# Masked attention: TensorE's blocks of one iteration in another order

### What does this kernel compute?

```python
q_prime, q_ls = _sb_features(q, proj, is_query=True)     # exp(log_feat - max) + 1e-4, M = 24
k_prime, k_ls = _sb_features(k, proj, is_query=False)
kv = jnp.cumsum(k_prime[..., :, :, None] * v[..., :, None, :], axis=-3)
global_out = jnp.einsum('bhlm,bhlmd->bhld', q_prime, kv)
mask = _local_mask(l)                                    # keep j <= i and j >= i - 128, else -10000
g_scores = jnp.einsum('bhmd,bhnd->bhmn', q_prime, k_prime) * SCALE + mask
l_scores = jnp.einsum('bhmd,bhnd->bhmn', q, k) * SCALE + mask
...
local_score = jax.nn.softmax(l_scores - log_norm, axis=-1) - global_qk * g_prime_scale
out = jnp.einsum('bhmn,bhnd->bhmd', local_score, v) + global_out * g_prime_scale
```

### What was edited?

In the masked attention the turn of the keys of group i stands ahead of iteration i (from i = 2) and no longer in iteration i - 1, followed by the turn of the queries of g. `scores_q` and `scores_k` can issue masks and scores apart: the mask of the first key scores comes right behind the feature turns, and the first key scores right behind the second query scores. The second key scores come ahead of the second feature block. ScalarE's copies are put in the same order.

```diff
+                if masked and 2 <= i < NG:
+                    out += [("K", i, "act")]
                 if has_g:
-                    out += [("F", g, "dve"), ("QT", g, "act")] if masked else [("QT", g, "dve")]
-                if masked and has_o and not has_g:
-                    out += [("O", o, "act")]
+                    out += [("QT", g, "act" if masked else "dve")]
+                if masked and has_g:
+                    out += [("F", g, "dve")]
...
-                    def scores_q(g, q):
+                    def scores_q(g, q, parts=("mask", "scores")):
...
-                    def scores_k(g, k):
-
-                        if k == 0:
-                            pe.wait_ge(*read(use_no["QT", g]))
+                    def scores_k(g, k, parts=("mask", "scores")):
+
...
-                        if masked:
+                        if masked and "mask" in parts:
                             n = P * k
...
+                        if "scores" not in parts:
+                            return
+                        if k == 0:
+                            pe.wait_ge(*read(use_no["QT", g]))
...
+                        if 2 <= i < NG:
+                            rows_T("K", i)
+                        if has_g:
+                            rows_T("QT", g)
                         if has_i:
                             scores_q(i, 0)
                         if has_g:
                             features_T(g)
-                            rows_T("QT", g)
+                            scores_k(g, 0, ("mask",))
                         if has_i:
                             scores_q(i, 1)
                         if has_g:
-                            scores_k(g, 0)
+                            scores_k(g, 0, ("scores",))
                             features(g, (0, 1))
                         if i + 1 < NG:
                             rows_T("Q", i + 1)
                         if has_o:
                             sums_T(o)
                         if has_g:
+                            scores_k(g, 1)
                             features(g, (2, 3))
-                            scores_k(g, 1)
-                        if i + 1 < NG:
-                            rows_T("K", i + 1)
                         if i in (1, 2):
                             key_max_T(("KM", "KB")[i - 1], 1)
                         if has_g:
                             sums(g, 0)
                             sums(g, 1)
...
+                            if 2 <= i < NG:
+                                copy_T(act, "K", i)
                             if has_g:
+                                copy_T(act, "QT", g)
                                 features_high(g)
-                                copy_T(act, "QT", g)
                                 exps(g, 0)
...
-                            if i + 1 < NG:
-                                copy_T(act, "K", i + 1)
```

More of the change, by code:

```diff
@@ L1167, in turn_T @@
                     return out
+                if masked and 2 <= i < NG:
+                    out += [("K", i, "act")]
                 if has_g:
-                    out += [("F", g, "dve"), ("QT", g, "act")] if masked else [("QT", g, "dve")]
-                if masked and has_o and not has_g:
-                    out += [("O", o, "act")]
+                    out += [("QT", g, "act" if masked else "dve")]
+                if masked and has_g:
+                    out += [("F", g, "dve")]
                 if i + 1 < NG:
                     out += [("Q", i + 1, "act")]
-                if masked and has_g and has_o:
+                if masked and has_o:
                     out += [("O", o, "act")]
-                if i + 1 < NG:
+                if i + 1 < NG and (i == 0 or not masked):
                     out += [("K", i + 1, "act")]
@@ L1312, in sg_bank @@
                         return ps[:, SGB[n], :]
-                    def scores_q(g, q):
+                    def scores_q(g, q, parts=("mask", "scores")):
                         banks = [sg_bank(("S", g, q, a)).rearrange("p (j n) -> p j n", n=L) for a in range(2)]
-                        if q == 0:
-                            pe.wait_ge(*read(use_no["Q", g]))
-                            pe.wait_ge(*read(use_no["K", g]))
-                        if masked:
+                        if masked and "mask" in parts:
                             if g == 0 and q == 0:
@@ L1328, in scores_q @@
                                           start=True, stop=False, skip_group_check=True)
+                        if "scores" not in parts:
+                            return
+                        if q == 0:
+                            pe.wait_ge(*read(use_no["Q", g]))
+                            pe.wait_ge(*read(use_no["K", g]))
                         for p in range(2):
```

### What does the profiler show before the change?

How to read it: one execution, slowest core, us unless ns; L and a number is a source line. 1 busy time by engine, 2 the same in 40 slices (tenths; PEclk the granted TensorE clock), 3 DMA queues, 4 the chain that set the end, 5 groups by cost and what they waited for, 6 DMA issues and landing times. The chain is left out here.

```text
span 752.1 us, 16729 instructions
## 1 busy us (share of the span) xinstructions
PE 679.6 (90%) x6918; PEld 425.7 (57%) x6918; DVE 508.1 (68%) x949; ACT 449.4 (60%) x656; POOL 93.0 (12%) x164
## 2 busy tenths in 40 slices
PE   5877999999999999999999998899995679769994
PEld 3543455555555555556555446676663545458883
DVE  5688798977788878898899004847663667662223
ACT  2532687787877887877878985535544246532222
POOL 1203310012120033100006200200000100020000
PEclk9987799999999999999999999959997869968998
DMA  8788045456335643564361000060000070000000
GB/s 291 142 129 148 17 66 67 54 72 85 50 46 77 85 59 39 75 86 65 47 125 3 1 2 1 1 224 16 1 2 1 1 223 1 12 5 1 1 1 29
DMA packets 23875, 44.15 MB, mean 59 GB/s; under 512 B 8824, under 2 KB 17272, under 8 KB 20916
## 3 DMA queue, kind: packets, MB, share of 16 engines
q1 hardware_dynamic: 22840, 42.30, 31.4%
q10 hardware_dynamic: 960, 0.79, 0.4%
HBM read 17.13 MB, written 0.52 MB: 23 GB/s over the span
## 5 line engine op out<-in xcount | busy, mean ns | idle before, releaser
L662 DVE TENSOR_REDUCE mx<-ps 128x1 f32<-128x512 f32 x448 | 282.7, 686 | 51.9 <-PE ps L774 51.2
L596 ACT ACTIVATE PT<-ps 128x1024 f32<-128x1024 f32 x256 | 259.7, 1024 | 60.1 <-PE ps L792 59.6
L808 PE MATMUL ps<-PT,Vg 128*32 128x256 f32 x2048 | 160.7, 392 | 0.9 <-issue 0.7
L774 PE MATMUL ps<-stack,QSx 48*128 48x512 f32 x512 | 137.4, 507 | 5.4 <-DVE mx L668 4.2
L792 PE MATMUL ps<-QTx,stack 50*128 50x256 f32 x1024 | 113.6, 288 | 4.8 <-ACT QTx L617 2.5
L792 PEld LDWEIGHTS ps<-QTx,stack 50*128 50x128 f32 x1024 | 104.2, 189 | 21.6 <-ACT PT L596 8.3
L774 PEld LDWEIGHTS ps<-stack,QSx 48*128 48x128 f32 x512 | 55.1, 189 | 107.8 <-DVE mx L662 57.8
L808 PEld LDWEIGHTS ps<-PT,Vg 128*32 128x32 f32 x2048 | 42.4, 108 | 36.6 <-ACT PT L596 2.2
L1529 ACT ACTIVATE PT<-ps 128x1024 f32<-128x1024 f32 x32 | 32.8, 1025 | 31.8 <-PE ps L1357 31.6
L1583 DVE TENSOR_REDUCE Qg<-ps 128x2 f32<-128x512 f32 x64 | 41.1, 684 | 13.8 <-PE ps L1333 13.3
L668 DVE TENSOR_REDUCE mx<-ps 128x2 f32<-128x1024 f32 x32 | 37.4, 1219 | 4.0 <-PE ps L774 4.0
(11 more groups left out here) (284 smaller groups left out, 813.9 us busy)
## 6 DMA issues: line engine op xcount, KB each, us to landing
stack<-kpt SPq DMA_DIRECT2D x180, 128.0 KB, 4.6
ctxn<-in_ctx_dram SPq DMA_DIRECT2D x8, 512.0 KB, 10.9
ctxT<-in_L_ffn_w_dram SPq DMA_DIRECT2D x8, 512.0 KB, 7.3
big<-in_L_ffn_w_dram SPq DMA_DIRECT2D x8, 512.0 KB, 7.5
stack<-kpt SPq DMA_DIRECT2D x20, 64.0 KB, 2.7
kpt<-in_L_attn_Wqkv_w_dram SPq DMA_DIRECT2D x1, 768.0 KB, 4.8
X<-in_x_dram SPq DMA_DIRECT2D x1, 512.0 KB, 4.3
out_dram<-X SPq DMA_DIRECT2D x2, 256.0 KB, 2.1
```

What stands on the lines that cost most here:

```text
L596: act.activation(PTs[s % 4], ST[s % 2], ACT.Exp, scale=SCALE).then_inc(s_probs, 1)
L662: dve.tensor_reduce(mx[:, g % 2, u % 8, u // 8:u // 8 + 1], max_bank(n), AX.X, ALU.max).then_inc(s_max_reduced, 1)
L774: pe.matmul(max_bank(n), QSx[t, g % 2, r // 2, :], stack[t, g % 2, r // 4, 512 * c:512 * c + 512], start=True, stop=True).then_inc(s_max_s ...
L808: mm = pe.matmul(ACC[32 * j:32 * j + 32, 0:L], Vg[:, g % 2, v0:v0 + 32], PTs[s % 4][:, L * j:L * j + L], start=(t == 0), stop=(t == SPG - 1))
```

### How fast was the old version?

| what | value |
|---|---|
| median of 3 runs | 752.79 us (751.13 to 753.37) |
| profiled execution | 753.79 us, span 752.1 us |
| TensorE matmul busy | 679.6 us, 90% of the span |
| VectorE busy | 508.1 us, 68% |
| ScalarE busy | 449.4 us, 60% |

### Did it help?

The kernel now needs 2.0% more time.

The changed kernel takes 767.42 us (median of four runs, 765.66 to 769.23) against 751.96 us of the kernel before beside it: ratio 1.0196, 95% interval 1.0160 to 1.0232, about 15 us slower (12.0 to 17.4 us by the interval). TensorE's matmuls are busy for 682.2 us of a span of 767.4 us, 89%; VectorE 507.6 us, ScalarE 450.7 us.

A forecast was written before the change was run, and what follows sets the result against it. TensorE bounds the masked stage. Per iteration 1.2 + 0.45 - 0.36, about 1.3 us; seven give 9 us, the shorter last one 0.8, the clock about 1: 11 us slower, 764 us, range 757 to 772.

The forecast's parts named there:

- The wait ahead of the value sums: Masked iteration, ahead of the value sums: TensorE waits about 1.2 us for VectorE's masked products of heads 2 and 3.
- The wait ahead of the first feature block: Masked iteration, ahead of the first feature block: TensorE waits 0.45 us for a bank freed by VectorE's first maximum.
- The changes of shape: TensorE in a masked iteration: thirteen changes of tile shape become nine, about 0.09 us each, gaining 0.36 us.
- The clock: Masked stage: TensorE's clock falls in the new idle stretches, costing about 1 us in all.

### Why was the prediction right in direction and size, and where its terms were off?

**Main cause.** The new order makes TensorE, which had no idle time in a masked iteration, wait for VectorE, above all ahead of the value sums: an iteration grows from 9.34 to 10.89 us at full clock. The seven distances between the eight starts of value sums make this at most 10.9 us of the 14 to 15 us that were measured; with the iteration ahead of the first start, which has the two waits too (0.60 and 1.21 us), it is at most 12.4 us (8 x 1.55; the first and the last iterations are not full ones). The rest goes with TensorE's clock: with the longer wait filled by matmuls that compute nothing, the clock rose (0.938 to 0.940 over the execution in four timings, 0.922 to 0.930 in the eight of the changed kernel) and about 8 us came back, while the iteration stayed at 10.9 us. A table of the runs, each against the kernel before on its chip (767.42 us changed; 766.93 us repeated):

| what was run | iteration at full clock, us | 7 x excess over 9.34 | measured excess, us (ratio - 1 times the time before) | clock, first to last value sums |
|---|---|---|---|---|
| kernel before | 9.34 | 0 | 0 | 0.96 |
| joined scores alone | 9.66 | 2.2 | 2.0 (its interval includes 0) | 1.00 |
| changed, key turn and feature block put back | 9.73 | 2.7 | 3.3 | 0.91 |
| changed, feature block alone put back | 10.24 | 6.3 | 6.4 | 0.95 |
| changed, two products cut to a third | 10.35 | 7.1 | 6.9 | 0.95 |
| changed, wait filled with matmuls | 10.89 | 10.9 | 6.0 | 1.00 |
| changed (two timings) | 10.89 | 10.9 | 14.7, 14.0 | 0.90, 0.94 |

Four altered kernels follow the iteration within 0.6 us (1.2 us if eight are counted). The last two rows have the same iteration, and differ by 8 us in the direction of their clock. The clock of the table is that of one profiled execution each and does not order the rows by itself: the third row has 0.91 and follows its iteration all the same.

**The wait ahead of the value sums: right.** The prediction was that with features directly ahead of the sums, the masked products of heads 2 and 3 (1.02 us) are no longer covered, and TensorE waits about 1.2 us. It waits 1.16 us. With the products cut to a third of their columns, from 1.02 to 0.49 us, the wait fell to 0.62 us; with the second key scores back between features and sums it fell to 0.40 us and the time to 759.63 us. The profile named ScalarE's exponential as the releaser, but that had been done for 0.91 us, and with the key scores put back the sums began while it was still running.

**The wait ahead of the first feature block: mechanism right, size off.** Put at 0.45 us, for the query turn that had gone from there; it is 0.61 us. What it missed: saved changes of shape at the joined scores lie ahead of the same wait. The maximum that frees the bank ended 3.14 us after the start of the first query scores in both kernels (530.50 + 0.68 - 528.04 and 544.61 + 0.68 - 542.15), while TensorE's own way from there to the features fell from 3.33 us (531.37 - 528.04) to 2.62 us (545.38 - 542.15 - 0.61). Of these 0.71 us, 0.45 are the query turn and about 0.26 the saved changes; 0.10 us were slack behind the maximum, and 0.61 us are the wait. VectorE frees the bank at its own time, so TensorE merely comes earlier and waits longer. No run put the query turn alone back, so this split is worked out and not shown. With the joined scores alone, TensorE's own work shrank by 0.27 us, but the second query scores came later, VectorE lost 0.32 us, and the iteration grew to 9.66 us.

**The changes of shape: size right in the work, not in the time.** Four at about 0.09 us were to give 0.36 us; TensorE's busy time in an iteration fell by 9.34 - 8.99 = 0.35 us. Those at the joined scores only lengthened the wait behind them. The Trainium skill, "TensorEngine Tiling (Array Packing)", Key Properties, says that a change of tiling mode drains TensorE; the trace agrees as far as these 0.35 us for four changes.

**A wait left out.** Idle time is 10.89 - 8.99 = 1.90 us, and 1.16 + 0.61 account for 1.77 us. The other 0.13 us lie mainly between the first query mask and its scores, which now wait for ScalarE's copy of the key turn that stands just ahead: 0.51 us from mask to scores in the changed kernel, 0.31 us with the key turn put back.

**The clock: the step that failed.** The prediction gave it 1 us, a size that no run shows. Against the 12.4 us that all eight iterations can make at most, the changed kernel lost about 2 us more; the intervals of its two timings reach down to 12.0 and 11.2 us, so this alone would not settle it. What does is that filling the 1.16 us wait with matmuls, with the iteration unchanged, brought the time from 14 to 15 us over the kernel before to 6 us over it. In that run the clock was 1.00 from the first to the last value sums; in two profiles of the changed kernel 0.90 and 0.94, and there the stretch took 79.96 and 76.98 us instead of 73.45 us, and the stretch behind it 183.57 and 182.10 us instead of 178.48 us. Not all of the 8 us is a loss by the change: the kernel before, at 0.96, loses some to the clock too. The forecast of 764 us, 757 to 772, held because the main wait was sized rightly, this missing term was of a few microseconds, and the range had room for a lower clock.

**What stays open.** Behind the masked iterations the changed kernel took 183.57 and 182.10 us in its two profiles, the other six profiles 178.5 to 180.2 us. It fits a clock that is lower there (0.82 and 0.83 against 0.84 to 0.86), but nothing shows what links these later matmuls, the same in every kernel, to the order of the masked ones. Nor is it shown why a fall comes in one iteration and not in the next of equal work. The kernel before falls too, at 563 us, behind 0.37 us of idle time and more than 60 us with none in brackets; so idle time as the cause of each single fall is argued, and what is shown is that filling the longer wait brought clock and time back.

### What carries over to other kernels?

When an engine runs in program order and has no idle time, a block that seems to stand in the way of a grouping may be what covers another engine's work: before moving it, find the wait behind it and subtract the other engine's duration. A saving that lies ahead of a wait on another engine is worth nothing until that engine is earlier as well. New idle time on TensorE can cost more than its length: here 1.90 us of it in an iteration did, and 0.59 to 1.35 us did not measurably. Look at the granted clock of the single iterations.

### What did the runs show of the hardware that was not expected?

With idle times of 1.16 and 0.61 us in an iteration of 10.89 us the granted clock fell in one of four full iterations, at 550 us in one profile and at 542 us in the other, and made it 12.33 and 12.32 us long. Idle time of that size is not needed for a fall: in the kernel before the clock fell at 563 us, behind 0.37 us. With four matmuls that compute nothing in the longer gap, and 0.18 us of bracketed idle time left there, no fall is seen from the first to the last value sums, and the kernel is about 8 us faster. The Trainium skill, "TensorE: Matmul & The Clock Gate", section "A second HAM failure mode: psum-queue depth-cycling", tells of a kernel whose short idle times between groups of matmuls let the clock swing between its two levels; the traces of the changed kernel agree, with the numbers above.
